# One graph layer on 8192 nodes: a_high laid out tile by tile, and the order of the opening stages

## What was changed

1. `a_high` is laid out as [slot, tile, 512] and not as [slot, 16 groups, 64]. ScalarE writes it so, through a rearranged pattern. GpSimd's subtraction of 1024 elements becomes two of 512. L916 and L918 read a tile's 512 rounded columns as one run; L917 still reads `a_low` in 16 runs.
2. The opening of VectorE: two `reduce_x` go with each of the first 8 `reduce_u`, so that all 16 stand ahead of `norms`; two more `reduce_u` are done before the units, and the transpose of unit 0 moves ahead of `scale`.
3. The opening of ScalarE: Ln and Tanh are taken a step earlier, `PX_AHEAD` goes from 9 to 6, and the second load of `adj` is issued earlier.
4. The second part of `x` is loaded by two queues.

```diff
-PX_AHEAD = 9
+PX_AHEAD = 6
-        a_high = sb("a_high", [P, HIGH_SLOTS, GROUPS, SPLIT_TILES * R], F32R)
+        a_high = sb("a_high", [P, HIGH_SLOTS, SPLIT_TILES, ROWS], F32R)
...
-                load_x_part(sp, n, range(QUADS) if n > 0 else QUADS_OF_SP)
+                load_x_part(sp, n, range(QUADS) if n >= 2 else QUADS_OF_SP)
...
             for g in range(PART_UNITS):
-                reduce_x(g)
+                reduce_x(2 * g)
+                reduce_x(2 * g + 1)
                 reduce_u(g)
             norms()
             ask_first_log()
-            for g in range(PART_UNITS, PART_UNITS + X_SQUARES):
-                reduce_x(g)
-            reduce_u(PART_UNITS)
+            for g in range(PART_UNITS, PART_UNITS + 3):
+                reduce_u(g)
             ask_first_tanh()
...
-            reduce_u(PART_UNITS + 1)
+            reduce_u(PART_UNITS + 3)
             coefs_and_h()
             ask_h_log()
-            for g in range(PART_UNITS + X_SQUARES, PERIOD):
-                reduce_x(g)
+            turn(0, 0)
             scale()
-            for n in range(TURNED_EARLY):
+            for n in range(1, TURNED_EARLY):
                 turn(0, n)
-            first = [... enumerate(range(PART_UNITS + 2, PERIOD))]
+            first = [... enumerate(range(PART_UNITS + 4, PERIOD))]
...
-                a.activation(a_high[:, h % HIGH_SLOTS, :, :], a_in[slot][:, :, columns_of(at)], ACT.Copy)\
+                a.activation(a_high[:, h % HIGH_SLOTS, :, :].rearrange("p i (g r) -> p g i r", r=R),
+                             a_in[slot][:, :, columns_of(at)].rearrange("p g (i r) -> p g i r", r=R), ACT.Copy)\
                     .then_inc(high_made, 1)
...
+            load_x_part(act, 1, QUADS_OF_ACT)
...
-                run(((12, take_first_log), (13, take_first_tanh)), g)
+                run(((11, take_first_log), (12, take_first_tanh)), g)
             load_adj(act, 0, FILLED_BY_SP, QUADS_OF_ACT)
-            for g in range(4):
+            take_px(0)
+            take_h_log()
+            take_px(1)
+            take_px(2)
+            scale_L(0)
+            take_px(3)
+            scale_L(1)
+            load_adj(act, 0, FILLED_BY_SP + 1, QUADS_OF_ACT)
+            for g in range(4, PX_AHEAD):
                 take_px(g)
-            take_h_log()
-            for g in range(4, 6):
-                take_px(g)
-            scale_L(0)
-            take_px(6)
-            scale_L(1)
-            for g in range(7, PX_AHEAD):
-                take_px(g)
-            load_adj(act, 0, FILLED_BY_SP + 1, QUADS_OF_ACT)
             scale_L(2)
             scale_L(3)
...
-                pool.wait_ge(high_made, h + 1)
-                last = g_e.tensor_tensor(a_low[slot][:, :, columns_of(at)], a_in[slot][:, :, columns_of(at)],
-                                         a_high[:, h % HIGH_SLOTS, :, :].bitcast(F32), ALU.subtract)
+                for i in range(SPLIT_TILES):
+                    columns = slice(at + R * i, at + R * (i + 1))
+                    rounded = a_high[:, h % HIGH_SLOTS, i, :].rearrange("p (g r) -> p g r", r=R)
+                    if i == 0:
+                        pool.wait_ge(high_made, h + 1)
+                    last = g_e.tensor_tensor(a_low[slot][:, :, columns], a_in[slot][:, :, columns],
+                                             rounded.bitcast(F32), ALU.subtract)
...
-                            rounded = a_high[:, h % HIGH_SLOTS, :, R * i:R * (i + 1)]
+                            rounded = a_high[:, h % HIGH_SLOTS, i, :]
...
-                            t_e.matmul(bank, L_high[:, high, :], rounded, start=False, stop=False)
+                            t_e.matmul(acc[j], L_high[:, high, :], rounded, start=False, stop=False)
                             t_e.matmul(bank, L_high[:, high, :], rest, start=False, stop=False)
-                            last = t_e.matmul(bank, L_low[:, tile, :], rounded, start=False,
+                            last = t_e.matmul(acc[j], L_low[:, tile, :], rounded, start=False,
```

More of the change, by code:

```diff
@@ L603, in _ @@
                                 (b_layer, b_layer, b_sq[:, 1:2])), 2))
-            reduce_u(PART_UNITS + 1)
+            reduce_u(PART_UNITS + 3)
             coefs_and_h()
             ask_h_log()
-            for g in range(PART_UNITS + X_SQUARES, PERIOD):
-                reduce_x(g)
+            turn(0, 0)
             scale()
-            for n in range(TURNED_EARLY):
+            for n in range(1, TURNED_EARLY):
                 turn(0, n)
-            first = [(LATE_SUMS + i // 2, lambda g=g: reduce_u(g)) for i, g in enumerate(range(PART_UNITS + 2, PERIOD))]
+            first = [(LATE_SUMS + i // 2, lambda g=g: reduce_u(g)) for i, g in enumerate(range(PART_UNITS + 4, PERIOD))]
             first += zip(LATE_DVE, number_stages(1))
```

## The computation

```python
def norm(v): return maximum(||v||, 1e-7)                      # of each row
def log0(y): return arctanh(clip(norm(y), 0, 1 - 1e-6)) * y / norm(y)
def exp0(v): return tanh(norm(v)) * v / norm(v)
def h_mul(x, W): return exp0(log0(x) @ W)
def h_add(x, y):
    xy, x2, y2 = sum(x * y), sum(x * x), sum(y * y)           # of each row
    return ((1 + 2 * xy + y2) * x + (1 - x2) * y) / maximum(1 + 2 * xy + x2 * y2, 1e-7)

h = h_add(h_mul(x, embed), embed_bias)
neigh = exp0(adj @ log0(h))                                   # the large product
out = h_add(h_mul(concatenate((x, neigh), 1), layer), layer_bias)
return layernorm(x + out)
```

## The kernel as it stood

| | before |
|---|---|
| time, median of 3 runs | 935.26 us |
| profiled execution, its own time | 933.68 us |
| profiled execution, span of the trace | 931.8 us |
| PE busy (TensorE matmul) | 885.2 us, 95% |
| PEld busy (TensorE weight load) | 545.7 us, 59% |
| DVE busy (VectorE) | 781.4 us, 84% |
| ACT busy (ScalarE) | 398.8 us, 43% |
| POOL busy (GpSimd) | 698.5 us, 75% |
| chain that ended last | PE 80%, DVE 8%, ACT 5% |
| data moved | 282.02 MB, mean 303 GB/s |

### Its profile

How to read it: one execution, slowest core, us unless ns; L and a number is a source line. 1 busy time by engine, 2 the same in 40 slices (tenths; PEclk the granted TensorE clock), 3 DMA queues, 4 the chain that set the end, 5 groups by cost and what they waited for, 6 DMA issues and landing times.

```text
span 931.8 us, 9970 instructions
## 1 busy us (share of the span) xinstructions
PE 885.2 (95%) x3096; PEld 545.7 (59%) x3096; DVE 781.4 (84%) x1408; ACT 398.8 (43%) x694; POOL 698.5 (75%) x410
## 2 busy tenths in 40 slices
PE   7789999999999999999999999999999999998970
PEld 7645455666565665656666566666565665655640
DVE  3998977698879888888889888888889888987976
ACT  6841544344334433354334433354334433353432
POOL 7560699687878879787877879787877878778740
PEclk9999999999999999999999999999999999998995
DMA  9999999999999999999999999999999999999510
GB/s 198 214 317 314 314 315 324 324 322 338 320 318 321 352 333 321 330 336 351 325 324 321 352 337 333 327 336 347 319 322 325 348 336 331 320 318 309 168 26 19
DMA packets 283908, 282.02 MB, mean 303 GB/s; under 512 B 9936, under 2 KB 281936, under 8 KB 283856
## 3 DMA queue, kind: packets, MB, share of 16 engines
q1 hardware_dynamic: 147056, 140.99, 53.0%
q10 hardware_dynamic: 133920, 132.53, 47.6%
q0 software_dynamic: 2880, 7.87, 2.8%
HBM read 277.15 MB, written 4.19 MB: 302 GB/s over the span
## 4 chain that ended last, share of the span: by engine, by line
PE 80%; DVE 8%; ACT 5%; ACTq 2%; issue 2%; POOL 1%; DMA 0%; SPq 0%; DVEq 0%
PE psum L904 45%; PE psum L918 11%; PE psum L917 11%; PE psum L916 11%; ACTq L278 2%; DVE a_in L370 2%; PE psum L964 2%; ACT L L696 1%; PE psum L965 1%; ACT L L664 1%; ACT u_squared L668 1%; ACT y L656 1%; DVE psum L387 0%; DVE psum L386 0%; DVE y L549 0%
## 5 line engine op out<-in xcount | busy, mean ns | idle before, releaser
L824 POOL TENSOR_TENSOR a_low<-a_in,a_high 128x1024 fp32r<-128x1024 f32 x236 | 557.1, 2379 | 142.5 <-ACT a_high L634 141.8
L370 DVE STREAM_TRANSPOSE a_in<-a_in 128x2048 f32<-128x2048 f32 x256 | 574.8, 2288 | 68.6 <-DMA a_in<-adj 67.2
L904 PE MATMUL psum<-a_in,L 128*128 128x512 f32 x1104 | 515.6, 594 | 0.0
L634 ACT ACTIVATE a_high<-a_in 128x1024 fp32r<-128x1024 f32 x236 | 248.3, 1057 | 449.4 <-issue 199.0
L904 PEld LDWEIGHTS psum<-a_in,L 128*128 128x128 f32 x1104 | 207.5, 190 | 170.6 <-issue 147.9
L916 PE MATMUL psum<-a_high,L_high 128*128 128x512 f32 x472 | 283.2, 600 | 0.0
L917 PE MATMUL psum<-a_low,L_high 128*128 128x512 f32 x472 | 189.2, 401 | 0.0
L918 PE MATMUL psum<-a_high,L_low 128*128 128x512 f32 x472 | 188.6, 400 | 0.0
L916 PEld LDWEIGHTS psum<-a_high,L_high 128*128 128x128 f32 x472 | 89.1, 189 | 69.2 <-issue 56.7
L917 PEld LDWEIGHTS psum<-a_low,L_high 128*128 128x128 f32 x472 | 89.4, 189 | 67.2 <-issue 56.5
L918 PEld LDWEIGHTS psum<-a_high,L_low 128*128 128x128 f32 x472 | 88.7, 188 | 22.7
(11 more groups left out here) (196 smaller groups left out, 541.3 us busy)
## 6 DMA issues: line engine op xcount, KB each, us to landing
a_in<-adj SPq DMA_DIRECT2D x260, 512.0 KB, 10.1
a_in<-adj ACTq DMA_DIRECT2D x252, 512.0 KB, 12.2
x_rows<-x POOLq DMA_DIRECT2D x32, 128.0 KB, 6.2
x_all<-x SPq DMA_DIRECT2D x28, 128.0 KB, 4.9
out<-y POOLq DMA_DIRECT2D x28, 128.0 KB, 5.8
x_all<-x SPq DMA_DIRECT2D x6, 64.0 KB, 2.5
out<-y SPq DMA_DIRECT2D x6, 64.0 KB, 1.8
x_all<-x ACTq DMA_DIRECT2D x2, 64.0 KB, 2.0
```

The source lines that it names most:

```text
L370: v.transpose(unit, unit).then_inc(unit_turned, 1)
L634: a.activation(a_high[:, h % HIGH_SLOTS, :, :], a_in[slot][:, :, columns_of(at)], ACT.Copy)\
L824: last = g_e.tensor_tensor(a_low[slot][:, :, columns_of(at)], a_in[slot][:, :, columns_of(at)], a_high[:, h % HIGH_SLOTS, :, :].bitcast(F3 ...
L904: last = t_e.matmul(bank, L[:, UNIT_TILES * w + i, :], a_in[slot][:, :, at + R * i:at + R * (i + 1)], start=begins and i == (SPLIT_TILES i ...
```

## Timing with the edit

Slower: a run takes 0.59% more time than it did.

The changed kernel takes 942.86 us (median of 20 runs) against 936.04 us for the kernel before (20 runs, taken beside them). The two medians are 6.8 us apart. The ratio on record, over more runs of the changed kernel (39), is 1.0059, 95% interval 1.0037 to 1.0081: 3.5 to 7.6 us slower, 5.5 in the middle. All times of one kernel are compared with those of the kernel before that ran beside it.

A forecast was written before the change was run, and what follows sets the result against it. The prediction took TensorE to set the pace from unit 20 on. From 935 us it took 22 for the layout, then added 9 for the opening and 1 for the DMA: 923 us, range 913 to 942.

The forecast's parts named there:

- TensorE sets the pace in steady state: From unit 20 on, the chain was taken to run through TensorE without a break, at 3.14 us a unit.
- The 0.024 us: Excess of each fp32r matmul, put down to 16 operand runs; joining them in four of six gives 22 us over 236 units.
- weight loads are not the cause: On TensorE, eight loads with their matmuls pass in 0.97 us, 0.12 each, so they do not explain the 0.024 us.
- The opening loses 9 us net: Before the first unit: `norms` waits for 16 squares, not 8, so that unit starts some 9 us later.
- the second part of `x`, forecast to land earlier: In the opening, the earlier load of x would end the sixteenth square at about 33 us instead of 34.
- three projections between units: Three more projections add 2 to 3 us on PE; a shorter ScalarE queue gives back about as much.
- One microsecond for the DMA: In steady state, a 3% shorter unit wants about 345 GB/s, just at the limit, so 1 us comes off the gain.
- The way to the other side: Rival: the 0.237 us belongs to fp32r itself, leaving only the late opening, about 944 us; no separate chance given.

## Afterwards

### Why the prediction was wrong: the runs were not the cost

The forecast was 923 us, 13 less than before; measured is 942.86 us against 936.04, ratio 1.0059 (1.0037 to 1.0081), just past the upper end of the range (942). The main cause of the measured outcome is the order of the sums on VectorE: `norms` waits for all 16 squares that GpSimd makes at 1.80 us each, where it waited for 8, and the first unit of the large product starts at 62.2 us and not at 48.2. With that order alone put back the kernel took 934.73 us against 939.63 for before, ratio 0.9958 (0.9932 to 0.9984), some 9.5 us better than the whole change. Where the first unit of a block first appears in the chain, the changed kernel is 13.5 us late (188.23 against 174.72), and this order alone accounts for 8.1 of them. The load of `x` by two queues accounts for about 1.5, and up to 4 are left for the other moves of the opening, which were not taken apart.

- **TensorE sets the pace in steady state.** Right: the first units of blocks follow each other in the chain at 52.03 us before and 51.71 after, without a pause in most blocks.
- **The 0.024 us by which an fp32r matmul (0.237 us) exceeds 512 columns at 2.4 GHz (0.213 us) is the price of 16 separate runs, so the layout gives 22 us.** This is the step that failed. The layout gave 0.32 us a block, 4.7 us over 236 units; spread over the 64 matmuls of a block whose runs it joins, that is 0.005 us each. The mean pitch of the six went from 0.237 to 0.233. And it did not sit with these: the matmul of `a_low`, with 16 runs before and after, went from 0.239 to 0.235 us, and that of `a_high` with another of `a_high` behind it took 0.233 us with 16 runs and 0.233 with one. Reading in 64 runs of 8 elements in place of one run lengthened a block by 0.21 us only, and cutting each of these matmuls in two of 256 columns cost 0.0084 us for each matmul more. So the excess is neither the runs nor, for its larger part, a fixed cost of an instruction: it grows with the columns of an fp32r matmul at the granted clock of 1.00. What makes it was not found. That weight loads are not the cause was borne out (they follow each other at 0.12 us where the matmuls are cut in two), but this left the runs and fp32r itself standing, and the sum took the first alone. The Trainium skill ("TensorE: Matmul & The Clock Gate", section "Wait — 56ns, not 53.3ns?") has N / 2.4 GHz plus some 2.5 ns from one warm matmul to the next. The fp32 instructions here agree, at 0.430 us for two cycles a column (1024 / 2.4 GHz is 0.427); the fp32r ones, at 0.233 to 0.237, do not, and here the measurement decides. The Trainium skill ("Advanced Engine Details and Errata", section "Memory Cachelines") has full speed in SBUF while accesses share a line of 16 bytes at least twice over; runs of 8 floats that cost 0.003 us a matmul agree with it.
- **The opening loses 9 us net.** Right in mechanism, too small. `norms` began 13.5 us later and not 10: the second part of `x`, forecast to land earlier, landed later. Its last piece, issued at 3.12 us on ScalarE's queue, took 5.13 us to land, where it had taken 3.29 on SyncE's, and GpSimd's second square began at 8.32 us and not at 6.42. Then `norms` stood 1.2 us behind the end of the last square, a gap that the forecast did not have. The rest went as forecast: three projections between units cost 3 x 0.89 us, and the 3.8 us for which TensorE waited on ScalarE ahead of the fourth and fifth units went away. The clock was not in the sum: after 12.8 us without a matmul TensorE worked at a granted clock of 0.50 until about 51 us. That cost little, since `norms` was 13.5 us late and the end of `scale` behind it 13.4. The clock fell to 0.51 once more from 61 to 64 us, and the first unit took 1.1 us longer for it. With the old layout and the same opening, after an idle stretch of 13.6 us, there was no second fall, so it does not belong to every run. With the order of the sums put back the first unit still began 5.3 us later than before the change, so a part of the loss does not hang on the sums.
- **One microsecond for the DMA.** It could not be tested: a unit became 0.6% shorter and not 3%, and the DMA moved 337 GB/s in the steady stretch against 336.
- **The end was not priced.** At the last start of a block in the chain (about 800 us) the changed kernel is 9.6 us late, at the end 7.6. With the opening changed and the old layout kept, the kernel took 942.70 us against 940.82, ratio 1.0052 (1.0014 to 1.0089): the layout's 4.7 us cannot be seen in the total. Layout alone took 937.86 us against 939.63, ratio 0.9974 (0.9935 to 1.0014). Part of what TensorE gains in its own pace is lost where ScalarE, held by its issues of `adj` loads, lifts a block late; in one trace this cost 3.45 us within two blocks, in another 7.7. That this happens more often at the faster pace was not shown.
- **The way to the other side** (the 0.237 us belongs to fp32r itself, and only the late opening is left, 944 us) is very nearly what happened, at 942.86 us. That the figure fits so well is in part luck: the opening lost 13.5 us and not 9, the layout gave 3.9 in the trace and not nothing, and the end gave 2. It had too small a chance: nothing in the trace of before spoke for the runs, and one row spoke against them, as the fp32 matmuls of the same kernel read the same 16 runs at 0.430 us, 0.003 above their 0.427.

### What to carry to other kernels

A difference between a measured pitch and the nominal one has several possible owners; before it is put into a sum, look in the same trace for an instruction that shares the suspected thing (here the fp32 matmuls with the same 16 runs, 0.003 us above nominal and not 0.024), and where nothing settles it, carry both cases with like weight. When sums are gathered ahead of a chain of small dependent steps, compare the pace of their producer with that of the one they join: 1.80 us a square against 1.53 us a unit of the embedding, and twice as many of them, moved `norms` by 13.5 us; put back alone, the order of the sums gave 11.9 us of it there, and 8.1 us where the first block line stands (188.23 us in the changed kernel). A transfer moved to a second queue need not land earlier: look at what that queue already holds, and at the time from issue to landing (5.13 us here against 3.29).

### What the runs showed of the hardware

- An fp32r matmul of 128x512 follows the next at 0.233 to 0.237 us (mean of the six of a unit) at a granted clock of 1.00, 9 to 11% above one column a cycle; two of 256 columns take 0.241 together.
- The moving operand of an fp32r matmul may lie in runs of 8 or 32 floats at almost no cost: 0.233 us with 16 runs and 0.233 with one where two matmuls of `a_high` follow each other. Per joined matmul a block became 0.005 to 0.007 us shorter from 16 runs to one, and 0.003 longer from one to 64; the first of these also fell on matmuls whose runs did not change.
- After 12.8 us without a matmul the granted clock was 0.50 (1.2 GHz) from 40 to 50 us, in which TensorE was three quarters busy. It was 1.00 from 55 to 60 us and 0.51 again from 61 to 64, behind 3 us in which TensorE was busy for 1.13.
- A GpSimd subtraction of 1024 elements took 2379 ns, two of 512 took 2566 together (2 x 1283).
